# GpSimd gates the context between two halves of the x weights, ScalarE halves the base planes, and two orders are changed

**Profiler page.** How to read it: one execution, slowest core, us unless ns; L and a number is a source line. 1 busy time by engine, 2 the same in 40 slices (tenths; PEclk the granted TensorE clock), 3 DMA queues, 4 the chain that set the end, 5 groups by cost and what they waited for, 6 DMA issues and landing times.

```text
span 106.6 us, 2586 instructions; the slowest of 8 cores (105.0 to 106.6 us)
## 1 busy us (share of the span) xinstructions
PE 93.8 (88%) x879; PEld 71.9 (67%) x879; DVE 81.5 (76%) x287; ACT 65.6 (62%) x181; POOL 52.6 (49%) x72
## 2 busy tenths in 40 slices
PE   6999989699999899975999999998977969888890
PEld 2366557366876799975999797875754828555590
DVE  0848979939988999869538499969489797897531
ACT  5029993898989158896001365968859959471230
POOL 7141699949999999999400069980000210300000
PEclk9999999999999999999589999999999999999999
DMA  2699999999994000000000000000000000000001
GB/s 75 143 250 240 302 290 311 337 325 332 310 289 167 7 3 6 0 0 0 0 6 0 0 3 0 6 0 0 0 0 6 3 0 0 6 0 0 0 3 49
DMA packets 5725, 9.24 MB, mean 87 GB/s; under 512 B 464, under 2 KB 4944, under 8 KB 5712
## 3 DMA queue, kind: packets, MB, share of 16 engines
q1 hardware_dynamic: 5712, 9.08, 29.2%
HBM read 8.95 MB, written 0.13 MB: 85 GB/s over the span
## 4 chain that ended last, share of the span: by engine, by line
PE 25%; POOL 24%; ACT 13%; DMA 11%; DVE 10%; SPq 9%; issue 4%; POOLq 0%; DVEq 0%; ACTq 0%
POOL spl L737 14%; DMA base<-in_base 11%; PE bank L997 8%; ACT probs L321 6%; SPq L688 5%; PE bank L299 4%; POOL spl L749 4%; DVE bank L468 3%; ACT keys L357 3%; PE bank L178 2%; PE bank L1030 2%; PE bank L334 2%; ACT ctx_kan_u L512 1%; PE bank L1039 1%; PE bank L1034 1%
## 5 line engine op out<-in xcount | busy, mean ns | idle before, releaser
L737 POOL TENSOR_TENSOR spl<-spl,scaler 128x384 f32<-128x384 f32 x24 | 23.7, 1013 | 3.4 <-DMA spl<-in_spline 3.4
L334 PE MATMUL bank<-first,probs 128*128 128x128 f32 x112 | 18.4, 285 | 2.0 <-ACT keys L357 1.4
L321 ACT ACTIVATE probs<-bank,cross_row_max 128x256 f32<-128x256 f32 x32 | 13.5, 496 | 6.7 <-DVE cross_row_max L468 6.6
L334 PEld LDWEIGHTS bank<-first,probs 128*128 128x128 f32 x112 | 12.5, 141 | 7.1 <-ACT keys L357 2.5
L178 PE MATMUL bank<-idle_in 128*128 128x512 bf16 x49 | 15.8, 440 | 1.0 <-DVE idle_in L1222 1.0
L351 DVE COPY keys<-bank 128x512 f32<-128x512 f32 x17 | 11.6, 688 | 3.6 <-PE bank L334 3.5
L468 DVE CUSTOM_DVE_ANT_0 bank<-bank,mask_q 128x256 f32<-128x256 f32 x32 | 12.5, 460 | 2.1 <-PE bank L299 2.1
L321 ACT ACTIVATE probs<-bank,self_row_max 128x128 f32<-128x128 f32 (+1 forms) x32 | 11.0, 455 | 0.8 <-DVE self_row_max L446 0.8
L539 POOL TENSOR_TENSOR ctx_kan_planes<-ctx_kan_planes,cross_o_feat 128x128 f32<-128x128 f32 x2 | 0.9, 456 | 19.0 <-ACT ctx_kan_planes L506 19.0
L178 PEld LDWEIGHTS bank<-idle_in 128*128 128x128 bf16 x49 | 5.6, 115 | 5.2 <-issue 3.0
L997 PE MATMUL bank<-x_kan_planes,spl 128*128 128x128 f32 x64 | 8.9, 297 | 0.0
(11 more groups left out here) (149 smaller groups left out, 212.3 us busy)
## 6 DMA issues: line engine op xcount, KB each, us to landing
spl<-in_spline SPq DMA_DIRECT2D x12, 384.0 KB, 10.0
out_w<-in_out_w SPq DMA_DIRECT2D x1, 640.0 KB, 12.7
scaler<-in_scaler SPq DMA_DIRECT2D x3, 192.0 KB, 6.3
base<-in_base SPq DMA_DIRECT2D x1, 576.0 KB, 12.0
rope_c<-in_rope SPq DMA_DIRECT2D x1, 576.0 KB, 13.5
ffn_i<-in_ffn SPq DMA_DIRECT2D x1, 576.0 KB, 14.9
uniform<-in_uniform SPq DMA_DIRECT2D x1, 256.0 KB, 8.5
mask_q<-in_mask_q SPq DMA_DIRECT2D x1, 256.0 KB, 11.4
```

Of the source, the lines that this page charges most:

```text
L321: nc.scalar.activation(probs[u % len(probs)][:, at], self.score_bank(u)[:, at], ACT.Exp, bias=self.row_max[t][:, h:h + 1], scale=self.sign ...
L334: last = nc.tensor.transpose(o[:, c:c + P], probs[u % len(probs)][:, (n * nk + kt) * P:(n * nk + kt + 1) * P], ident)
L737: nc.gpsimd.tensor_tensor(dst, spl[:, r, c], scaler[:, r], ALU.mult).then_inc(done, 1)
```

**Timings so far.**

| | before |
|---|---|
| time, median of 3 runs | 109.14 us (108.79 to 109.3) |
| profiled execution | 108.36 us, span 106.6 us on its slowest core |
| spans of the cores | 105.0 to 106.6 us |
| busy share | PE 88%, DVE 76%, PE loads 67%, ACT 62%, POOL 49% |
| chain that ended last, by engine | PE 25%, POOL 24%, ACT 13%, DMA 11%, DVE 10%, SP's queue 9% |

**Task.**

```python
x = x + self_attention(layernorm(x))                  # causal, 16 heads of 8
x = x + xattn(layernorm(x), ctx, ctx, mask)           # a KAN makes q, k, v
x = x + ffn(layernorm(x))

def kan_linear(x, base_w, spline_w, spline_scaler):   # x has 384 features: x, ctx, ctx
    base = silu(x) @ base_w.T
    sw = spline_w * spline_scaler[..., None]          # 8 coefficients for each weight
    return base + b_splines(x).reshape(N, -1) @ sw.reshape(384, -1).T

def xattn(q, k, v, mask):
    qkv = kan_linear(concatenate(q, k, v), ...)       # then rope, scores + mask, softmax, values
    return kan_linear(context, ...)
```

**Patch.** GpSimd's first four scalings go k, k, v, v in place of k, v, k, v. The sum of the base planes moves from behind the fourth context plane to behind the seventh. The two halvings of the base planes move to ScalarE, behind the context's tanh, with a semaphore of their own. The x weights are made in plane order, with the context gates behind the fourth of them; the x gates move ahead of the output weights. On ScalarE the copy of the extra products moves behind the exponentials of units 4, 5 and 6 and one copy of values, and the context's squares, which overwrite the same bank, now wait for it.

```diff
@@ GpSimd @@
                 pool.wait_ge(ld["scaler"], 16)
+                for c in PLANE_ORDER[:2]:
+                    scale(1, c, kan_w(1, c), ctx_scaled)
+                pool.wait_ge(ld["scaler_v"], 16)
+                for c in PLANE_ORDER[:2]:
+                    scale(2, c, spl[:, 2, c], ctx_v_scaled)
                 for i, c in enumerate(PLANE_ORDER):
+                    if i < 2:
+                        continue
                     scale(1, c, kan_w(1, c), ctx_scaled)
-                    if i == 0:
-                        pool.wait_ge(ld["scaler_v"], 16)
                     scale(2, c, spl[:, 2, c], ctx_v_scaled)
...
-                    if i == 3:
+                    if i == 6:
                         pool.wait_ge(ld["base"], 16)
                         nc.gpsimd.tensor_tensor(base[:, 1], base[:, 1], base[:, 2], ALU.add).then_inc(base_summed, 1)
-                        pool.wait_ge(base_summed, 1)
-                        nc.gpsimd.tensor_scalar(kan_w(1, NB), base[:, 1], 0.5, None, ALU.mult).then_inc(kan_w_ready[1], 1)
                 pool.wait_ge(ld["scaler_x"], 16)
-                for c in STEPS:
-                    if c == NB:
-                        nc.gpsimd.tensor_scalar(kan_w(0, NB), base[:, 0], 0.5, None, ALU.mult).then_inc(kan_w_ready[0], 1)
-                    else:
-                        scale(0, c, kan_w(0, c), kan_w_ready[0])
+                for i, c in enumerate(PLANE_ORDER):
+                    if i == 4:
+                        for t in range(NT):
+                            ctx_kan.pool_silu(pool, t)
+                    scale(0, c, kan_w(0, c), kan_w_ready[0])
+                for t in range(NT):
+                    x_kan.pool_silu(pool, t)
                 pool.wait_ge(ld["out"], 16)
...
-                for t in range(NT):
-                    ctx_kan.pool_silu(pool, t)
-                for t in range(NT):
-                    x_kan.pool_silu(pool, t)
@@ ScalarE @@
+                def halve_base(n):
+                    act.wait_ge(ld["base"], 16)
+                    if n:
+                        act.wait_ge(base_summed, 1)
+                    nc.scalar.activation(kan_w(n, NB), base[:, n], ACT.Copy, scale=0.5).then_inc(base_halved, 1)
...
                 ctx_kan.act_clip(act, 0, 0)
-                extra_to_sbuf()
                 for u in range(4, 6):
                     self_att.act_exp(act, u)
                 self_att.act_values(act, 0, 0)
                 self_att.act_exp(act, 6)
+                extra_to_sbuf()
                 self_att.act_values(act, 0, 1)
                 self_att.act_exp(act, 7)
+                await_(act, extra_out, 0)
                 ctx_kan.act_square(act, 0, 0)
...
                 for t in range(NT):
                     ctx_kan.act_tanh(act, t)
+                halve_base(1)
+                halve_base(0)
                 self_att.act_flip_out(act, 1)
@@ TensorE @@
                 def weights_wait(w, i):
-                    if w and i < 2:
+                    if i == STEPS.index(NB):
+                        pe.wait_ge(base_halved, 1 + (w == 0))
+                    elif w and i < 2:
                         pe.wait_ge(first_kan_w_ready, i + 1)
                     else:
-                        pe.wait_ge(kan_w_ready[w], i - 1 if w else i + 1)
+                        planes = i + (i < STEPS.index(NB))
+                        pe.wait_ge(kan_w_ready[w], planes - 2 if w else planes)
```

**Outcome.** New time over old: 0.952, so faster.

The changed kernel takes 103.91 us (103.6 to 104.27, 4 runs) against 109.22 us (108.79 to 109.34, 4 runs): ratio 0.952, 95% interval 0.948 to 0.956, so 5.3 us or 4.8% faster.

The account below looks back on a forecast made before the run. GpSimd was taken to bound the kernel up to the last context gate, at 49.91 us. The terms 2.4 + 0.9 - 0.5 + 0.3 gave 3.1 us saved, hence 106.0 us, with 104.8 to 107.5 holding it 8 times in 10.

Parts of the forecast that it names:

- The late gate costs 2.4 us: At TensorE's gated products: context gates end near 40 us, so the twelve matmuls finish by 48.7 instead of 51.1, 2.4 us.
- the new order of the first four scalings: On GpSimd, ahead of the last context gate: about 1.0 us less before the second scaling.
- The fall of the granted clock follows the idle, 0.9 us come back: At TensorE's 32 matmuls after the idle: 4.62 us would become about 3.7, most of that 0.9 us regained.
- About 0.5 us are given back, because VectorE's planes for x's second tile come late: VectorE's planes for x's second tile end at 52.1 us, TensorE wants them from about 51.3: some 0.5 us lost.
- The earlier exponentials may give 0.3 us: On ScalarE: the earlier exponentials of units 4 and 5 may give 0.3 us.
- The halvings fit in ScalarE's idle: On ScalarE: the halvings, about 0.5 us each, fit in its 1.99 us idle before the flip copy.
- The starting point: The time before the change from which the prediction took its 3.1 us sum to reach 106.0 us.

**Why the prediction was right in direction and too small in size.**

The main cause is that GpSimd's list no longer ends on the path. GpSimd works through one list in order, and TensorE had to wait for the context's gated plane until GpSimd had scaled all weights, waited 1.49 us for the base planes, halved two planes and made three planes of output weights; the last context gate ended at 49.91 us. After the change it ends at 40.62, TensorE's 1.57 us wait is gone, and its first x gated product starts at 48.08 instead of 51.03 us. What shows that it is the length of the list, and not one move in it: with the gates moved forward alone the kernel before took 106.7 us in place of 109.1, since TensorE then waited 1.37 us for the x gate; with the gates put back to their late place in the changed kernel it took 104.18 us against 103.91, without a wait. The two halvings given to ScalarE, 2.35 us of GpSimd's time, were never moved alone, so how the gain divides between them and the wait for the base planes is not shown.

Point by point:

- *The late gate costs 2.4 us.* Right: 2.46 us between the two traces, beside the 0.49 us by which TensorE arrives earlier. About 0.4 of it is already the low clock: the six gated matmuls from 49.96 us on took 1.07 us to the next row, and 0.67 after the change. One item under it was wrong without harm: the new order of the first four scalings was to save 1.0 us, but GpSimd waited again, 0.76 and 0.94 us, for planes not yet landed, and its first sum started 0.12 us later than before.
- *The fall of the granted clock follows the idle, 0.9 us come back.* The mechanism was right, the term too small. It priced only the 32 matmuls of x's planes, which gave 0.88 us. The four gated matmuls ahead of them also ran at the lower of the two levels (1.2 instead of 2.4 GHz) and gave 0.50 more, 1.38 together; what lies behind the 32 took the same time before and after (3.53 and 3.52 us from the rotation to the first scores). Seven idle matmuls put into the gap, with the gates still late, kept the clock at 0.998 or more on all cores and made the kernel before 1.1 us faster, 107.94 against 109.06 us. The Trainium skill, page "TensorE: Matmul & The Clock Gate", section "What's actually happening", says that "the default state is throttled, and activity releases the throttle"; that agrees with a clock that falls behind the idle and stays up when the idle is filled.
- *About 0.5 us are given back, because VectorE's planes for x's second tile come late.* This step failed outright. It left these planes at the time they had in the kernel before, 52.1 us, but the work ahead of them moved forward too. They ended at 50.43: VectorE's clip ahead of them started 0.74 us earlier (46.57 against 47.31) and took 0.29 us where it had taken 1.10. TensorE ran the four gated and 32 other matmuls of x without a wait.
- *The earlier exponentials may give 0.3 us.* Too small: TensorE came to the gated products 0.49 us earlier, and with the copy of the extra products put back ahead of the exponentials the changed kernel took 104.60 us against 103.91, 0.7 us. Made alone in the kernel before, the earlier exponentials moved it from 108.90 to 108.66 us, with an interval that reaches from no change to 1.1 us: there TensorE waited on five cores, up to 1.01 us, for the last of the context's weights and then for the gate, both from GpSimd's list. That they pay in full only when this list is out of the way fits these numbers, but the interval does not settle it.
- *The halvings fit in ScalarE's idle.* Right: 0.92 us for both, with 1.16 us of the gap left.
- *The starting point.* The sum was taken from the profiled execution, which took 108.36 us, and subtracted from the median of the timed runs, 109.14. The terms as measured, 0.49 + 2.46 + 1.38 = 4.33, explain the profiled pair (108.36 to 103.9, 4.5 us); the other 0.8 us of the timed 5.3 lie in the difference between that execution and the median. With the terms as measured the same subtraction gives 104.8 us, the lower end of the range; the 0.8 puts the time below it. The spans of the cores show that the profiled execution was a short one: its slowest core took 106.6 us, while in 26 later runs of the kernel before the slowest core took 106.6 to 108.2, and in each of them it was a core whose clock had fallen. A likely source is the time at which the base planes land, which differs from core to core and which only the kernel before passes on: in one execution with the gap filled, two cores whose base planes were summed at 22.72 and 24.96 us had spans of 104.7 and 106.9. Whether the landings did this in the timed runs is not shown, since their timelines were not taken. When the base sum alone was moved out of the way, the kernel took 107.78 us against 108.90 and not the 105.8 that such reasoning gave: the clock still fell on two cores, and the slowest core sets the time.

So the parts cannot be added up from single trials: 1.1 us for the gap filled, 1.1 for the base sum later, 2.3 for the gates alone, 0.2 for the exponentials alone, 5.3 together. The first three overlap, as each gives back some of the clock's cost, and each single move left a wait for GpSimd's list at or near the same place.

**What to carry to other kernels.**

When one engine's in-order list feeds the critical engine, compare the moment at which each of its products is asked for with the moment at which it is ready, and sum what stands ahead of it, waits for transfers included. Where within the list the product stands costs little as long as it comes in time: here 0.27 us by the medians. Price an idle of TensorE with what the granted clock does behind it, over all the matmuls that run slow, and look at every core: the slowest one sets the time, and its idle may be the shortest of all. Before subtracting a sum from a median, compare the profiled execution's own time with that median.

**What the runs showed of the hardware.**

- The fall of the clock is decided core by core. In the kernel before, six of eight cores showed it and two did not, one of these with the latest gates of all (the last began at 50.35 us on core 4). With the base sum moved later, two cores had the same 1.57 and 1.56 us wait at the same moment: one ran its next 32 matmuls in 4.72 us and ended at 105.9, the other in 3.74 us and ended at 104.4.
- A shorter gap did not bring the clock down here. With the gates alone moved, TensorE idled 0.78 to 1.39 us ahead of the x gate on the eight cores, and no core's clock fell in four runs; in the kernel before the gaps were 1.57 to 2.19 us, and six of eight cores fell. With only the exponentials made earlier, one of ten runs had no fall on any core and took 107.35 us, the others 108.43 to 109.18.
- A VectorE instruction with one tensor operand, which like its result lies in SBUF (128x256, float), took 1.10 us in the kernel before, at 47.31 us, while GpSimd was busy almost without a break, and 0.29 us after the change, at 46.57 us, where GpSimd had just gone idle. The Trainium skill, page "SBUF — State Buffer", section "Who interferes with whom", says that such instructions may take the port pair that VectorE shares with GpSimd, and that the later of the two waits until the other has ended. The two rows agree with that in direction; but a busy GpSimd alone does not bring the stretch: at 48.33 us of the kernel before the same kind of instruction took 0.28 us beside a GpSimd instruction that started at the same moment and took 0.58 us. The stretch of 0.81 us is also longer than any single GpSimd instruction beside it (0.4 to 0.6 us). Neither was pursued.
